# A new head for a gated cross-attention and feed-forward kernel: first layernorm turned by TensorE, first batch's keys computed alone

### What does this kernel compute?

```python
def attention(query, ctx, mask):
    q = split_heads(query @ Wq + bq)          # 16 heads of 32
    k = split_heads(ctx @ Wk + bk)
    v = split_heads(ctx @ Wv + bv)
    scores = einsum('bhqd,bhkd->bhqk', q, k) / sqrt(32)
    scores = where(mask == 0, -1e9, scores)
    attn = einsum('bhqk,bhkd->bhqd', softmax(scores), v)
    return merge_heads(attn) @ Wo + bo

def ffn(x):
    gate, up = x @ (w_gate / 127).T, x @ (w_up / 127).T
    return (silu(gate) * up) @ (w_down / 127).T

x = x + tanh(g_xattn) * attention(layernorm(x), ctx, mask)
x = x + tanh(g_ffn) * ffn(layernorm(x))
```

### Which lines change?

- TensorE turns the normalised x of batch 0 by products with the identity into PSUM (`turn_first_layernorm`). ScalarE takes the high part of each 128-row chunk from PSUM into `xt_hi`, VectorE the low part into `xt_lo`. The DMA transposes of that layernorm go.
- The keys of batch 0 are computed alone and first, 77 columns for each chunk; ScalarE and VectorE write them from PSUM into `k_blocks`. The keys of batches 1 to 3 and 4 to 7 follow in eight pieces in steps 0, 2 and 4.
- The key and value biases become a fifth product, a bias row times a row of ones; copies to staging go, and the value remainder moves from GpSimd to VectorE, with four buffers instead of two.
- wg, wu and wo are loaded early from SyncE's queue, behind the others; before, ScalarE's queue issued wg and wu.
- The first query chunk does its products with the high part of wq first and waits for the low part only then.
- GpSimd clears `wg_lo` after the split of wq. The step tables are new.

```diff
+V_STEP = [1, 3, 4, 6, 7, 8, 9, 11]
+KEY_STEPS = {0: (0, 1, 2), 2: (3, 4, 5), 4: (6, 7)}
+LARGEST_STEPS = {2: [(WG, 0)], 4: [(WG, 1), (WG, 2)], 5: [(WG, 3)], 7: [(WU, 0)], 8: [(WU, 1), (WU, 2)],
+                 9: [(WU, 3)], 10: [(WO, 0)], 13: [(WD, 0), (WD, 1)], 14: [(WD, 2), (WD, 3)]}
+ACROSS_STEPS = {1: WV, 6: WG, 10: WU, 11: WO, 15: WD}
+SPLIT_STEPS = {0: [(WG, 0)], 1: [(WG, 1)], 3: [(WG, 2)], 5: [(WG, 3)], 8: [(WU, 0), (WU, 1)], 9: [(WU, 2)],
+               10: [(WU, 3)], 12: [(WO, 0)], 13: [(WD, 0)], 15: [(WD, 1)]}
...
 # sync
+            sp.dma_start(ctx_sb[:, :, 0:CT], ctx_t[:, :, 0:CT]).then_inc(ctx_loaded[0], 16)
+            sp.dma_start(bk_line[:, :], bk_row).then_inc(row_loaded, 16)
+            sp.dma_start(pt_sb[:, :, :], wq.rearrange("(k p) n -> p k n", p=P)).then_inc(wq_loaded, 16)
...
-            turn_layernorm(0, 0)
             sp.dma_start(wv_sb, wv.rearrange("(k p) n -> p k n", p=P)).then_inc(wv_loaded, 16)
-            sp.wait_ge(const_set, 3)
-            sp.wait_ge(k_lo_done, 1)
-            for j in range(HPC):
-                part = slice(HD * j, HD * (j + 1))
-                sp.dma_start(k_rows[part, :, CT * j:CT * (j + 1)], k_parts[part, :, 0:CT]).then_inc(k_first, 16)
...
+            sp.dma_start(stage_a[:, :].rearrange("p (k n) -> p k n", k=KD),
+                         wg_t.rearrange("(k p) n -> p k n", p=P)).then_inc(wg_loaded, 16)
+            sp.dma_start(stage_b[:, :].rearrange("p (k n) -> p k n", k=KD),
+                         wu_t.rearrange("(k p) n -> p k n", p=P)).then_inc(wu_loaded, 16)
+            sp.dma_start(x1[:, :, :], wo.rearrange("(k p) n -> p k n", p=P)).then_inc(wo_loaded, 16)
             load_x(1)
...
 # scalar
+            for k in range(KD):
+                high_turned(k)
             split_weights(WQ, wq_hi[:, :, :], pt_sb[:, :, :])
...
             copy_q(0, 0)
             copy_q(0, 1)
+            first_keys()
             copy_q(0, 2)
             first_batch()
...
 # vector
+            low_turned(0)
             weight_scales(WQ)
+            for k in range(1, KD):
+                low_turned(k)
+            low_weights(WQ, wq_lo[:, :, :], pt_sb[:, :, :], wq_hi[:, :, :])
             query_scales()
...
             largest(CX, ctx_sb.rearrange("p k n -> p (k n)"))
             largest(KB, bk_sb[:, :])
+            low_queries(0, 0)
+            key_scales()
+            first_keys()
+            score_scales()
+            low_queries(0, 1)
             mask_caps(0)
...
 # tensor
+            def turn_first_layernorm():
+                for t in range(TT):
+                    pe.wait_ge(xn_done[0], t + 1)
+                    for k in range(KD):
+                        mm = pe.matmul(big[k][:, P * t:P * (t + 1)], xa[:, t, P * k:P * (k + 1)], ident[:, :],
+                                       start=True, stop=True)
+                        if t == TT - 1:
+                            mm.then_inc(xt_done, 1)
+
+            def key_products(bank, c, cols):
+                chunk = slice(P * c, P * (c + 1))
+                return products(bank, [(wk_sb[:, k, chunk], ctx_sb[:, k, cols]) for k in range(KD)] +
+                                [(bk_line[:, chunk], ones[:, 0:cols.stop - cols.start])])
...
+            first_keys()
             pe.wait_ge(ident_set, 2)
+            turn_first_layernorm()
+            across(GROUP_OF[WQ])
             query_chunk(0, 0)
+            query_chunk(0, 1)
             across(GROUP_OF[KB])
             query_chunk(0, 2)
+            scores(0, 0, 0)
             query_chunk(0, 3)
             scores(0, 0, 1)
             first_batch()
```

More of the change, by code:

```diff
@@ L228, in attention_block @@
         q_bank = [big[n] for n in (2, 3, 4, 1)]
-        k_bank = big[0:3] + [aux] + [big[0]] + big[2:5]
-        v_bank = [aux] + [big[b % 2] for b in range(B - 1)]
+        k0_bank = aux[:, 0:KEYS].rearrange("p (c s) -> p c s", c=KD)
+        k_bank = [(big[3], big[4], aux)[n % 3] for n in range(2 * KD)]
+        v_bank = [big[b % 2] for b in range(B)]
         small_loaded = sem("small_loaded")
@@ L281, in attention_block @@
         v_done = sem("v_done")
-        k_copied = sem("k_copied")
+        row_loaded = sem("row_loaded")
+        xt_done = sem("xt_done")
+        k0_done = sem("k0_done")
+        k0_hi_done = sem("k0_hi_done")
+        k0_lo_done = sem("k0_lo_done")
         k_hi_done = sem("k_hi_done")
@@ L288, in attention_block @@
         qk_scaling = sem("qk_scaling")
-        k_first = sem("k_first")
         k_loaded = sem("k_loaded")
-        v_copied = sem("v_copied")
         v_hi_done = sem("v_hi_done")
         v_lo_done = sem("v_lo_done")
-        v_stored = [sem("v_stored0"), sem("v_stored1")]
+        v_stored = [sem(f"v_stored{n}") for n in range(4)]
         v_loaded = sem("v_loaded")
@@ L331, in across_bank @@
         def across_bank(g):
-            if g < 3:
+            if g < 2:
                 return sc[:, :, :].rearrange("p t (n s) -> p (t n) s", s=P)
@@ L477, in first_batch @@
                 turn_layernorm(0, 1)
-                for half in (0, 1):
-                    sp.wait_ge(v_stored[half], 16 * 2 * B // 2)
+                for n in range(4):
+                    sp.wait_ge(v_stored[n], 16 * 2 * B // 4)
                 turn_layernorm(1, 0)
@@ L514, in _ @@
             sp.dma_start(wk_sb, wk.rearrange("(k p) n -> p k n", p=P)).then_inc(wk_loaded, 16)
[L515 to L521, removed]
+            sp.dma_start(ctx_sb[:, :, 0:CT], ctx_t[:, :, 0:CT]).then_inc(ctx_loaded[0], 16)
+            sp.dma_start(bk_line[:, :], bk_row).then_inc(row_loaded, 16)
+            sp.dma_start(pt_sb[:, :, :], wq.rearrange("(k p) n -> p k n", p=P)).then_inc(wq_loaded, 16)
+            for dst, src in ((bq_sb, bq), (bk_sb, bk)):
+                sp.dma_start(dst[:, :], src).then_inc(bias_loaded, 16)
+            sp.dma_start(ctx_sb[:, :, CT:B * CT], ctx_t[:, :, CT:B * CT]).then_inc(ctx_loaded[1], 16)
             load_mask(0)
@@ L661, in _ @@
             layernorm_scale1(0)
+            pool.wait_ge(w_lo_done, 1)
             clear(0, 0)
@@ L723, in high_values @@
             def high_values(b):
-                act.wait_ge(v_copied, b + 1)
-                wait(act, v_stored[b % 2], 16 * 2 * (b // 2))
-                act.activation(v_hi[0:CT, b % 2, :], v32[0:CT, b % 2, :], ACT.Identity).then_inc(v_hi_done, 1)
+                act.wait_ge(v_done, b + 1)
+                act.wait_ge(scale_done, SCALE_ORDER.index(VB) + 1)
+                wait(act, v_stored[b % 4], 16 * 2 * (b // 4))
+                act.activation(v_hi[0:CT, b % 4, :], v_bank[b][0:CT, :], ACT.Identity,
+                               scale=wscale[0:CT, VB:VB + 1]).then_inc(v_hi_done, 1)
             def high_attn(b, c):
@@ L750, in high_h, with first_keys, high_keys @@
                 act.activation(h_hi[:, m, :], hf[:, m % 2, :], ACT.Identity).then_inc(h_hi_done, 1)
-            def copy_keys(c, half):
-                n = KD * half + c
-                act.wait_ge(k_done, n + 1)
[L755 to L762, removed]
+            def first_keys():
+                act.wait_ge(k0_done, 1)
+                act.wait_ge(const_set, 4)
+                act.wait_ge(scale_done, SCALE_ORDER.index(KB) + 1)
+                for j in range(HPC):
+                    part = slice(HD * j, HD * (j + 1))
+                    act.activation(k_blocks[part, 0, :, CT * j:CT * (j + 1)], k0_bank[part], ACT.Identity,
+                                   scale=wscale[part, KB:KB + 1]).then_inc(k0_hi_done, 1)
+            def high_keys(n):
+                cols = KEY_COLS[n // KD]
+                act.wait_ge(k_done, n + 1)
+                act.activation(k_hi[:, n % KD, cols], k_bank[n][:, 0:cols.stop - cols.start], ACT.Identity,
                                scale=wscale[:, KB:KB + 1]).then_inc(k_hi_done, 1)
@@ L799, in first_batch @@
                         high_attn_half(n - 19)
-                    if n - 2 in V_STEP:
-                        high_values(V_STEP.index(n - 2))
                     if n == 0:
[L803 to L811, removed]
+                        copy_q(0, 3)
+                    for k in KEY_STEPS.get(n, ()):
+                        high_keys(k)
+                    if n - 1 in V_STEP:
+                        high_values(V_STEP.index(n - 1))
+                    if n == 6:
+                        act.wait_ge(k_lo_done, 2 * KD)
+                        act.dma_start(k_all[:, :, CT:B * CT], k_parts[:, :, CT:B * CT]).then_inc(k_stored, 16)
                     for w, quarter in SPLIT_STEPS.get(n, []):
                         split_in_parts(w, quarter)
-                    if n == 5:
+                    if n == 7:
                         act.wait_ge(w_hi_done, 2)
@@ L984, in key_scales, with first_keys, low_keys, low_turned @@
                 dve.wait_ge(qk_scaling, 5)
-            def low_keys(half):
-                cols = slice(HALF * CT * half, HALF * CT * (half + 1))
-                dve.wait_ge(k_hi_done, half + 1)
```

(183 more changed lines are left out.)

98 lines of the change are left out of this document (29 added, 69 removed).

### What does the profiler show before the change?

One profiled execution on the slowest core, in us unless ns is written; L12 is line 12 of the kernel. 1 busy time (PEld: TensorE's weight loads), 2 busy tenths in 40 slices (PEclk: granted clock), 3 DMA queues, 4 the chain that ended last, 5 costly groups with the idle time before them and its releaser, 6 DMA issues.

```text
span 854.5 us, 14444 instructions
## 1 busy us (share of the span) xinstructions
PE 787.3 (92%) x4252; PEld 350.8 (41%) x4252; DVE 592.1 (69%) x1175; ACT 505.0 (59%) x1543; POOL 330.3 (39%) x363
## 2 busy tenths in 40 slices
PE   4495647999999999999999999999999999999998
PEld 3152212444444444444444444444444444434443
DVE  6588776587576767775867777777768587845441
ACT  2168773798159933894289716992499428941330
POOL 4006356244424443353424532543244343552230
PEclk9698857999999999999999999999999999999999
DMA  6757857434842466236535474347524662543001
GB/s 226 245 205 223 211 107 142 110 75 90 185 122 49 89 146 134 81 75 128 136 96 98 86 174 109 61 92 168 146 49 78 145 132 80 96 100 74 13 0 50
DMA packets 236950, 98.89 MB, mean 116 GB/s; under 512 B 213896, under 2 KB 219640, under 8 KB 236792
## 3 DMA queue, kind: packets, MB, share of 16 engines
q1 hardware_dynamic: 232440, 84.68, 43.9%
q10 hardware_dynamic: 4480, 13.85, 4.6%
HBM read 36.46 MB, written 11.54 MB: 56 GB/s over the span
## 4 chain that ended last, share of the span: by engine, by line
PE 47%; ACT 16%; DVE 6%; issue 4%; DMA 3%; ACTq 0%; POOL 0%; DVEq 0%; SPq 0%; POOLq 0%
PE big L1352 27%; PE big L1560 19%; ACT prob L710 9%; ACT stage_b L743 3%; DMA stage_b<-p 3%; DVE stage_b L1119 2%; DVE stage_b L1128 2%; ACT p L720 2%; PE aux L1460 1%; ACT stage_a L750 1%; DVE prob L1085 1%; DVE nmax L1092 1%; DVE p L1101 1%; ACT qa_hi L702 1%; PE sc L1442 0%
## 5 line engine op out<-in xcount | busy, mean ns | idle before, releaser
L594 POOL TENSOR_TENSOR stage_a<-stage_b,stage_a 128x512 f16<-128x512 f32 x96 | 111.2, 1158 | 289.0 <-ACT stage_a L750 289.0
L710 ACT ACTIVATE prob<-prob,nmax 128x77 f32<-128x77 f32 x512 | 176.2, 349 | 11.2 <-DVE nmax L1092 9.2
L1352 PE MATMUL big<-xt,wg_hi 128*128 128x512 f16 x768 | 182.0, 380 | 0.0
L1352 PE MATMUL big<-xt,wu_hi 128*128 128x512 f16 x768 | 181.6, 379 | 0.0
L1560 PE MATMUL big<-wd_hi,stage_a 128*128 128x512 f16 x768 | 169.8, 379 | 0.3 <-POOL stage_a L594 0.3
L1119 DVE SCALAR_TENSOR_TENSOR stage_b<-stage_b,big 128x512 f32<-128x512 f32 x96 | 65.7, 684 | 94.1 <-ACT stage_b L743 91.5
L582 POOL TENSOR_TENSOR prob<-prob,rsums 128x308 f32<-128x308 f32 x128 | 95.1, 760 | 81.7 <-DVE rsums L1097 81.7
L1352 PEld LDWEIGHTS big<-xt,wu_hi 128*128 128x128 f16 x768 | 74.0, 98 | 93.3 <-issue 6.0
L1560 PEld LDWEIGHTS big<-wd_hi,stage_a 128*128 128x128 f16 x768 | 73.7, 98 | 94.1 <-issue 5.5
L1352 PEld LDWEIGHTS big<-xt,wg_hi 128*128 128x128 f16 x768 | 70.5, 98 | 84.7
L692 ACT ACTIVATE xn<-xa 128x512 f16<-128x512 f32 x60 | 35.1, 623 | 115.5 <-DVE xa L1040 98.5
(11 more groups left out here) (141 smaller groups left out, 966.1 us busy)
## 6 DMA issues: line engine op xcount, KB each, us to landing
xa<-in_x SPq DMA_DIRECT2D x9, 1024.0 KB, 5.0
out<-x SPq DMA_DIRECT2D x28, 256.0 KB, 2.2
stage_a<-in_wg_t ACTq DMA_DIRECT2D x1, 3072.0 KB, 10.8
stage_b<-in_wu_t ACTq DMA_DIRECT2D x1, 3072.0 KB, 13.0
stage_a<-in_wd_t ACTq DMA_DIRECT2D x1, 3072.0 KB, 14.4
x<-in_x SPq DMA_DIRECT2D x12, 256.0 KB, 2.7
x<-in_x ACTq DMA_DIRECT2D x12, 256.0 KB, 2.7
wd_lo<-in_ctx_t SPq DMA_DIRECT2D x2, 616.0 KB, 9.1
```

The costliest lines, as they stand in the source:

```text
L594: pool.tensor_tensor(h_lo[:, m, :], hf[:, m % 2, :], h_hi[:, m, :], ALU.subtract).then_inc(h_lo_done, 1)
L710: ins = act.activation(cols, cols, ACT.Exp, bias=nmax[:, c % 2, t, j:j + 1], accum_out=psums[:, c % 2, t, j:j + 1])
L1352: mm = pe.matmul(bank, lhs, rhs, start=(n == 0), stop=(n == len(pairs) - 1))
```

### How long did it take before?

| what | value |
|---|---|
| time, median of 3 runs | 855.2 us (854.38 to 855.93) |
| the profiled execution | 856.33 us, span 854.5 us |
| busy in the span | PE 787.3, DVE 592.1, ACT 505.0, POOL 330.3 us |
| mean granted TensorE clock | 0.967 |
| DVE busy in 0:10, 10:20, ... 40:50 us | 3.66, 10.00, 9.47, 2.71, 6.43 us |
| DVE busy in 50:60, ... 120:130 us | 8.21, 9.27, 7.79, 8.99, 6.29, 9.76, 6.10, 8.61 us |
| PE busy in 50:60, ... 120:130 us | 10.00, 10.00, 4.98, 5.71, 6.88, 6.30, 3.77, 1.84 us |

### What did the forecast say?

A chain of waits, and behind it VectorE, was taken to bound the part ahead of the first projection. An earlier start of 16 us, less 9 of VectorE work, plus 4 recovered, gave about 11 us: 844 us, range 835 to 853.

### What happened to the run time?

The kernel now needs 2.1% more time.

The kernel with the new head takes 872.96 us, median of four runs (871.61 to 874.11), against 854.79 us for the kernel before beside it. The ratio is 1.0214 with a 95% interval of 1.019 to 1.0238, so it is slower by 18.3 us, where 11 us less were forecast. The profiled execution took 874.11 us, with a span of 872.3 us.

The account below looks back on a forecast made before the run.

Parts of the forecast that it names:

- what fills the steps: Ahead of the first projection: no engine full, a chain of waits decides, VectorE busiest with 65.0 of 80 us.
- 9 us of work moved onto it: In the sixteen steps: VectorE takes weight reductions, query and key remainders and value scales, some 9 us.
- the head's gain: Ahead of the sixteen steps: first masked scores at 37 to 39 us instead of 54.24, 15 to 17 us earlier.
- The waits I named: In the head: TensorE's 12.77 us wait for the layernorm transposes goes, and normalisation no longer runs beside GpSimd's clears.
- the normalisation: In the head: four tiles took 6.14 us beside GpSimd's clears; with the clears waiting, about half was expected.
- the turns, which I called small: In the head: TensorE turns the tiles itself in sixteen small products; queries begin at 22 to 23 us.
- The end of the stage: Behind the sixteen steps: the transposes at the end of the stage stay; no term in the sum.
- The way to a slower kernel that I had named: Probability transposes queue behind 8 MB of loads, steps slip about a microsecond each, all 16 us eaten: 858 us; slower 0.11.
- the sum: Over the part ahead of the first projection: 16 less 9 plus 4, about 11 us gained.
- where I had allowed 5: In the sixteen steps: 9 us given back to VectorE's moved work, 3 to 4 of it recovered by earlier loads.

Follow-up runs that it names:

- the eased last steps: Against the changed kernel, VectorE's step tables moved: reductions of wd to steps 12 (two), 13 and 14, low part of wo from 15 to 13; 873.60 us.

### Why was the prediction wrong?

**The outcome and its cause.** The kernel became 18.3 us slower (872.96 against 854.79 us), where 844 us were forecast. The cause is TensorE's float32 work in the sixteen steps of the first batch, in which its exponentials run beside the preparation of all later batches. After the change seven eighths of the keys, in eight pieces, stand in steps 0, 2 and 4, where two pieces had stood in the steps before, and every key and value got a bias row as a fifth product. A key piece takes 2.34 or 2.98 us, a value 4.60 us. TensorE ran without a hole from 47.19 to 84.8 us, ScalarE waited for every piece but the first, and the exponentials of the next step stood behind these waits. With the later key pieces cut to one product of five and the value rows left out, 25 us of TensorE's work, the kernel took 855.61 us, ratio 1.0007 to before: 17.7 of the 18.3 us were back.

**The step that failed: what fills the steps.** I said that no engine is full there, took VectorE for the busiest, summed 9 us of work moved onto it, and summed nothing for TensorE. The table of busy times before the change already had TensorE at 10.00 of 10 us from 50 to 60 and from 60 to 70 us, just where the key pieces were to go. TensorE's timeline of the kernel before shows the two key pieces ahead of the first scores, the two in the steps, and the first long hole only later:

```profile
49.37 4.31 PE L1352 MATMUL big<-wd_lo,wu_lo 128*128 128x308 f32 x16
...
58.29 4.31 PE L1352 MATMUL big<-wd_lo,wu_lo 128*128 128x308 f32 x16
...
84.29 0.44 PE L1442 MATMUL sc<-k_blocks,qa_hi 64*128 64x154 f16 x4 [9.31 <-DVE prob L1085]
```

About 25 us of work came to TensorE in the steps, 21.3 us of key pieces where 4.2 had stood and 8.1 us of value rows, and in order ahead of the scores that the next steps need. The bias rows of the later keys and the values alone, 13.2 us in the trace, cost 13.6 us: without them the kernel took 861.09 us. Taking some 10 us off VectorE's reductions gave 871.43 us, 2.5 us by the ratios, with intervals that overlap. VectorE was busy for 11.7 of the 20 us from 60 to 80 us after the change, TensorE for all 20. Over the whole execution TensorE's busy time rose from 787.3 to 813.7 us. TensorE also stood for 13.78 us ahead of 141.48 us after the change; whether the key pieces would cost less if they were spread over later steps was not tried.

**The size of the head's gain.** I forecast the first masked scores 15 to 17 us earlier; they came 8.6 us earlier, at 45.62 instead of 54.24 us. The waits I named did go: the hole of 12.77 us behind the DMA transposes, and most of the normalisation, 1.91 instead of 6.14 us. What I had not sized was TensorE's work in their place. The first batch's keys, in front of everything, took it from 9.76 to 19.94 us, while the tiles were normalised from 11.34 to 13.25 us, and the turns, which I called small, took 6.72 us more. So the queries began at 30.87 us, where I had put them at 22 to 23. With these first keys cut to one product each as well (beside the shorter later pieces, the values without rows and the eased last steps), the turns began at 12.02, the queries at 22.82 and the scores at 38.86 us, as forecast.

**The end of the stage.** I let the transposes at the end stay as they were, and so put this stretch at nothing. From the last exponentials to the first residual the kernel before took 15.9 us, after the change 20.3. Easing VectorE's last steps alone gave nothing (873.6 us); with the loads of the second batch's keys and mask back at their old place in SyncE's list as well it was 871.75 us, and the stretch 17.7 us. Both together are worth about 4 us, 1.0214 against 1.0167. What of the 4 us the place of the loads has by itself stays open.

**The way to a slower kernel that I had named.** I had given a slower kernel, 858 us, a chance of 0.11, by probability transposes that stand behind 8 MB of loads in one queue while VectorE's longer steps slip by a microsecond each. The sign came true and the mechanism did not. The DMA engines' share was 0.05 from 40 to 50 us and 0.00 from 50 to 60, and the first such transpose was issued at 63.58 us, when these loads had landed. Steps did slip, most of all in three places, by 5.9, 7.1 and 8.4 us, but behind TensorE's products.

**What of the sum held.** With the first and the later keys cut to one product each, the values without rows and VectorE's last steps eased, the kernel took 847.55 us, ratio 0.9925, 6.4 us less than before where 11 were forecast. In its trace the first masked scores are 15.4 us ahead, as forecast; 3.4 us are lost from the first exponentials to the last, where I had allowed 5, and 5.1 us from there to the first residual, where I had allowed nothing. So the earlier start is real in a kernel whose TensorE has room, and part of it goes at the end of the stage. In that run keys and values are partial, so it is a measure of the chain and no better version.

### What carries over to other kernels?

Sum the moved work for each engine and each step, also for the engine that has room today: an idle share before the change is no room for what stands, in order, ahead of the next step's first product. A bias as a product row is priced as a whole product and not by its one row; the kernel before added both biases where an eviction read the tile anyway, which keeps them off TensorE (the change with its biases put back there was not tried). Work moved from a wait into a list that another engine reads in order brings the wait along.

### What did the runs show of the hardware that I had not expected?

- A product over one row costs TensorE as much as one over 128 rows. In the values after the change the four products of 128 rows take 3.59 us (69.07 to 72.66), 0.90 each, and the bias row 1.01 us (72.66 to 73.67). The Trainium skill, in "TensorE: Matmul & The Clock Gate", section "Why this matters for your kernels", states that a single product over 32 rows takes the same time as one over 128; the trace agrees, and shows it down to one row.
- The price of a float32 product in the head is not its price in the steps. The instructions of the sixteen turns start 0.21 us apart until 26.0 us and 0.11 us apart behind it, though the profile's granted clock reads 1.00 for both stretches (with the later keys cut short the same happens at 23.5 us). In the slow part the instructions of products with 77 columns start 0.21 us apart too, no closer than those with 128, and in the kernel before those with 308 columns 0.51 us (until 17.1 us). In the steps, products of 231, 308 and 512 columns took 0.44, 0.57 and 0.90 us, nearly in proportion.
- A tile's normalisation on VectorE took 1.54 us beside GpSimd's clears (four in 6.14) and 0.48 us without them (four in 1.91), where I had guessed that half the time would go.
- Less work can run slower: with the later keys cut short TensorE stood 3.93 us, and the next value took 5.43 instead of 4.60 us, with the granted clock at 0.86 in the stretch from 52 to 60 us, a mean of the full 2.4 and the half 1.2 GHz, instead of 1.00.
